# The head channels of a block brought to tokens by one DMA transpose in place of nine TensorE transposes

**Profiler page.** How to read it: one execution, slowest core, us unless ns; L and a number is a source line. 1 busy time by engine, 2 the same in 40 slices (tenths; PEclk the granted TensorE clock), 3 DMA queues, 4 the chain that set the end, 5 groups by cost and what they waited for, 6 DMA issues and landing times.

```text
span 3581.9 us, 59897 instructions; the slowest of 8 cores (3544.1 to 3581.9 us)
## 1 busy us (share of the span) xinstructions
PE 3498.5 (98%) x21610; PEld 1886.0 (53%) x21610; DVE 2331.7 (65%) x4218; ACT 1083.4 (30%) x1346; POOL 137.1 (4%) x260
## 2 busy tenths in 40 slices
PE   5999899999999999999999999999999999999999
PEld 4566555555555555555555555544444444444444
DVE  5445467777777777777777777774343666666666
ACT  4324334433434444334444444421111000000000
POOL 1000000000000000000000000000000000000000
PEclk8789999999999999999999999999999999999999
DMA  9478555656566666666666666657456988899785
GB/s 275 88 171 180 127 144 144 150 148 162 152 160 160 160 161 155 158 157 156 160 161 161 162 162 161 158 119 150 97 110 147 217 205 196 195 231 222 196 195 150
DMA packets 209918, 587.69 MB, mean 164 GB/s; under 512 B 23330, under 2 KB 99122, under 8 KB 167122
## 3 DMA queue, kind: packets, MB, share of 16 engines
q0 software_dynamic: 35440, 255.44, 38.3%
q1 hardware_dynamic: 163810, 303.15, 25.9%
q10 hardware_dynamic: 10368, 25.17, 2.1%
HBM read 751.96 MB, written 86.51 MB: 234 GB/s over the span
## 4 chain that ended last, share of the span: by engine, by line
PE 88%; DMA 5%; DVE 4%; issue 2%; ACT 1%; SPq 0%; DVEq 0%; ACTq 0%; POOLq 0%
PE bank L643 54%; PE bank L1034 28%; DMA xt<-x_oth 2%; DMA wr<-w_out_s 1%; DMA xt<-x_win 1%; PE bank L864 1%; DVE bst L1066 1%; PE bank L835 1%; PE bank L948 1%; PE bank L869 1%; PE bank L847 1%; DVE cacc L1105 1%; DMA ob<-xt_own 1%; DMA ob<-scr_o 0%; PE bank L879 0%
## 5 line engine op out<-in xcount | busy, mean ns | idle before, releaser
L643 PE MATMUL bank<-xn,wr 128*128 128x512 bf16 (+7 forms) x11936 | 2158.6, 339 | 4.4 <-issue 4.4
L643 PEld LDWEIGHTS bank<-xn,wr 128*128 128x128 bf16 x11936 | 1155.3, 99 | 871.0 <-issue 20.4
L1439 DVE TENSOR_TENSOR s<-wr 128x2048 bf16<-128x2048 bf16 x90 | 110.0, 1222 | 385.0 <-PE bank L1039 193.4
L1105 DVE SCALAR_TENSOR_TENSOR cacc<-hbc,convw_sb,cacc 128x1034 f32<-128x1034 f32 (+9 forms) x240 | 315.2, 1313 | 26.5 <-DVE cacc L1105 0.9
L1034 PE MATMUL bank<-x,wr 128*128 128x512 bf16 x1440 | 324.9, 380 | 4.8 <-DVE wr L1439 2.6
L1367 DVE SCALAR_TENSOR_TENSOR stt<-stt,eal,bank 128x64 f32<-128x64 f32 x896 | 212.0, 277 | 47.7 <-DVE stt L1367 0.5
L1034 PEld LDWEIGHTS bank<-x,wr 128*128 128x128 bf16 x1440 | 141.1, 98 | 176.5 <-issue 8.0
L1034 PE MATMUL bank<-px,wr 128*128 128x512 bf16 x960 | 214.3, 381 | 5.5 <-DVE wr L1439 3.6
L1034 PE MATMUL bank<-px,s 128*128 128x512 bf16 x960 | 214.5, 379 | 0.0
L1326 DVE TENSOR_SCALAR dd<-lbc,nacs 128x128 f32<-128x128 f32 x1024 | 206.4, 285 | 10.4 <-DMA lbc<-scr_acs 10.4
L1672 ACT ACT_TABLE_LOAD x72 | 92.4, 1283 | 378.2 <-DVE cacc L1105 378.2
(11 more groups left out here) (162 smaller groups left out, 3165.8 us busy)
## 6 DMA issues: line engine op xcount, KB each, us to landing
wr<-w_in_s POOLq DMA_DIRECT2D x145, 1024.0 KB, 10.3
lbc<-scr_acs SPq DMA_DIRECT2D x64, 1024.0 KB, 10.8
wr<-w_out_s POOLq DMA_DIRECT2D x64, 1024.0 KB, 11.1
wr<-w_ffn_s POOLq DMA_DIRECT2D x32, 1024.0 KB, 10.5
xt<-x_win SPq DMA_DIRECT2D x9, 2048.0 KB, 18.2
xt<-x_oth SPq DMA_DIRECT2D x8, 2048.0 KB, 12.7
gcb<-scr_G SPq DMA_DIRECT2D x64, 256.0 KB, 3.8
gcb<-scr_C SPq DMA_DIRECT2D x64, 256.0 KB, 4.3
```

The lines of the kernel that those rows point to most:

```text
L643: mm = pe.matmul(pb[:, 0:n], wr[i % 4][:, k * 128:(k + 1) * 128], xn[:, k * W + c0:k * W + c0 + n], start=(k == 0), stop=(k == 31 and extr ...
L1105: ve.scalar_tensor_tensor(cacc[:, 0:n], src[:, sh + k:sh + k + n], w[:, k:k + 1], cacc[:, 0:n], ALU.mult, ALU.add).then_inc(v_tap, 1)
L1439: ve.tensor_tensor(to, in0, in1, op).then_inc(v_s, 1)
```

**Starting point.**

| | us |
|---|---|
| time, median of 3 | 3565.62 |
| time of the profiled execution | 3583.44 |
| span of the profiled execution, slowest of 8 cores | 3581.9 |
| spans of the 8 cores | 3544.1 to 3581.9 |

**Task.**

```python
hs, Bx, Cx = jnp.split(silu(conv(hBC)), [INTER, INTER + G * N], axis=-1)   # 128 heads of 64 channels
X = (hs * dt[..., None]).reshape(b, nchunk, CH, H, P)                      # chunks of 128 tokens
decay_states = jnp.exp(A_cs[..., -1:] - A_cs)
states = jnp.einsum('bclhn,bclhp->bchpn', Bc * decay_states, X)
Y_diag = jnp.einsum('bclsh,bcshp->bclhp', M, X)
Y_off = jnp.einsum('bclhn,bchpn->bclhp', Cc, prev_states) * sdo[..., None]
y = Y_diag + Y_off + D * hs
out = x + out_proj(group_norm(y * silu(gate))) * silu(feed_forward(xn))
```

**Patch.** The nine transposes of each block on TensorE (into PSUM bank 2), their semaphore and their place in the steps go. SyncE issues one DMA transpose per block instead, from `hsT` into one of two new buffers `tk` (128 tokens x 9 chunks of 128 channels, bf16), once the silu of that block is done; it stands in SyncE's order between the load of `lbc` and the stores of `y` of the block before. VectorE then reads `tk` from SBUF in place of PSUM, in two operations of 1,024 elements a partition in place of four (640, 512, 384 and 512).

```diff
+        tk = [at(f"tk{i}", W, BF16, Z + 94752 + 2560 * i) for i in range(2)]
...
+        d_tk = sems("d_tk", 2)
...
                     sp.dma_start(out=lbc[:, :], in_=scr_acs[2 * b:2 * b + 2, :].rearrange("h t -> (h t)")
                                  .rearrange("(o f) -> o f", o=1).broadcast_to((128, 2048))).then_inc(d_lbc, 16)
+
+                    sp.wait_ge(a_conv, 17 + b)
+                    if b == 0:
+                        sp.wait_ge(t_q, 16)
+                    if b >= 2:
+                        sp.wait_ge(v_xdt, b - 1)
+                    sp.dma_start_transpose(out=tk[i][:, :].rearrange("t (c p) -> t c p", p=128), in_=hsT[i][:, :]
+                                           ).then_inc(d_tk[i], 16)
                 if b >= 1:
                     y_store(b - 1, 0)
                     y_store(b - 1, 1)
...
-            def transposes(b, part):
-
-                lo, n = (0, 5) if part == 0 else (5, 4)
-                pbf = bank[2][:, :].bitcast(BF16)
-                if part == 0:
-                    pe.wait_ge(a_conv, 17 + b)
-                if b > 0 or part == 1:
-                    pe.wait_ge(v_xdt, 2 * b + part)
-                for j in range(n):
-                    mm = pe.transpose(pbf[:, j * 128:(j + 1) * 128],
-                                      hsT[b % 2][:, (lo + j) * 128:(lo + j + 1) * 128], ident_sb[:, :])
-                mm.then_inc(t_x, 1)
-
             def states(b, part):
                 if part == 0:
-                    pe.wait_ge(v_xdec, 2 * b + 2)
+                    pe.wait_ge(v_xdec, b + 1)
                     pe.wait_ge(d_b[b % 2], 16 * (b // 2 + 1))
...
-                    pe.wait_ge(v_xdt, 2 * b + 2)
+                    pe.wait_ge(v_xdt, b + 1)
...
-                    if s == 0:
-                        transposes(b, 0)
-                    if s == 3:
-                        transposes(b, 1)
...
-            def scaled(b, dst, d0, m, src0, tab):
-                pbf = bank[2][:, :].bitcast(BF16)
-                return ve.tensor_tensor(
-                    dst[:, d0 * 128:(d0 + m) * 128].rearrange("s (c h p) -> s c h p", h=2, p=64),
-                    pbf[:, src0 * 128:(src0 + m) * 128].rearrange("s (c h p) -> s c h p", h=2, p=64),
-                    tab[:, :].rearrange("s (c h o) -> s c h o", h=128, o=1)[:, d0:d0 + m, 2 * b:2 * b + 2, :]
-                    .broadcast_to((128, m, 2, 64)), ALU.mult)
-
-            def tokens(b, part):
-                ve.wait_ge(t_x, 2 * b + part + 1)
-                if part == 0:
-                    if b > 0:
-                        ve.wait_ge(t_y, 2 * b)
-                    scaled(b, xdec, 0, 5, 0, decT).then_inc(v_xdec, 1)
-                    scaled(b, xdt, 0, 4, 1, dtT).then_inc(v_xdt, 1)
-                else:
-                    scaled(b, xdec, 5, 3, 0, decT).then_inc(v_xdec, 1)
-                    scaled(b, xdt, 4, 4, 0, dtT).then_inc(v_xdt, 1)
+            def tokens(b):
+
+                src = tk[b % 2][:, :].rearrange("s (c h p) -> s c h p", h=2, p=64)
+                ve.wait_ge(d_tk[b % 2], 16 * (b // 2 + 1))
+                if b > 0:
+                    ve.wait_ge(t_y, 2 * b)
+                for dst, c0, tab, done in ((xdec, 0, decT, v_xdec), (xdt, 1, dtT, v_xdt)):
+                    ve.tensor_tensor(
+                        dst[:, :].rearrange("s (c h p) -> s c h p", h=2, p=64), src[:, c0:c0 + 8, :, :],
+                        tab[:, :].rearrange("s (c h o) -> s c h o", h=128, o=1)[:, :, 2 * b:2 * b + 2, :]
+                        .broadcast_to((128, 8, 2, 64)), ALU.mult).then_inc(done, 1)
...
-                    tokens(b - 1, 0)
-                    tokens(b - 1, 1)
+                    tokens(b - 1)
```

More of the change, by code:

```diff
@@ L243, in build_nc @@
         t_bt, t_gp, t_rt = sem("t_bt"), sem("t_gp"), sem("t_rt")
-        t_x, t_st, t_y, t_ss = sem("t_x"), sem("t_st"), sem("t_y"), sem("t_ss")
+        t_st, t_y, t_ss = sem("t_st"), sem("t_y"), sem("t_ss")
         v_set, v_bn, v_mv, v_rec, v_sd, v_xn = (sem("v_" + n) for n in ("set", "bn", "mv", "rec", "sd", "xn"))
@@ L986, in seven @@
                         elif p == 2:
-                            pe.wait_ge(v_xdt, 128)
+                            pe.wait_ge(v_bt, 8)
                         elif p % 16 == 2:
```

**Outcome.** The kernel now needs 0.88% less time.

The time of the changed kernel is 0.9912 of the time before, with a 95% interval of 0.9882 to 0.9941. On the 3565.6 us of before that is about 3534 us, 31 us less. The fastest executions are 3531.2 us against 3565.0. (The medians of all executions, 3553.7 and 3585.8, hold disturbed ones as well and are not compared.) The profiled execution took 3533.2 us.

The account below looks back on a forecast made before the run. TensorE was taken to bound the blocks. Nine transposes leaving its stream save 0.50 us a block, 32 us over 64 blocks, with nothing for VectorE or the DMA: 3565.6 - 32 = 3534 us, range 3522 to 3640 us.

Parts of the forecast that it names:

- The bound: In the blocks TensorE is busy all 700 of 700 us at clock 1.00; what leaves its stream shortens the kernel equally.
- The size of the gain: In TensorE's stream, four transposes cost 0.22 us, 0.055 each; nine are 0.50 us a block, 32 us over 64 blocks.
- VectorE moves nothing: VectorE's scaling goes from four operations to two, about 2.6 us a block; VectorE has room, so no time changes.
- The new DMA is in time: The 288 KB DMA per block has 12.9 us to land; moving nearly like a load, it has some 4 us spare.
- The way to the other side: Transpose lands after 20 us, states wait 7 us a block, adding 450 us: about 3980 us; slower by over 2%: 0.30.
- one for one: TensorE's stream stands still for late states: 7 us a block over 64 blocks is priced at 450 us.

**Why the prediction was right.**

TensorE bounds the blocks, and the change takes nine small transposes out of its stream in each of them. Their place in that stream, 0.49 us a block, is the gain of 31 us.

**The bound.** The claim was that TensorE bounds the blocks, so that what leaves its stream shortens the kernel one for one. It held: in 700 us of the blocks TensorE was busy for 700.0 us before the change and 699.9 after.

**The size of the gain, 0.50 us a block and 32 us in all.** This was read off the distance between the start of four transposes and the start of the next large matmul, 0.22 us, and not off the busy time of the rows, 0.39 for four. Measured, the blocks are 0.49 us shorter each (30.7 us over 63 distances), and the kernel takes 0.9912 of its time (0.9882 to 0.9941), about 31 us less. The cause is shown by a run: with the nine transposes put back on TensorE as dead work, beside the new DMA and the new VectorE operations, the kernel took 0.9999 of the time before (0.9986 to 1.0012), and its blocks from first to last output took 1927.8 us, as before the change. The time saved is the place of nine small matmuls in TensorE's stream; the other parts of the change gave nothing.

**VectorE moves nothing.** The prediction priced the scaling at 2.6 us a block; it took 2.44 (two of 1.22 us). VectorE no longer waits for the transposes (154.7 us in the kernel before) but waits the longer for the states (107.5 us before, 232.7 after). Its idle time moved, and no gain came of it, as the run with the dead transposes shows.

**The new DMA is in time.** The prediction gave it 12.9 us and reckoned with a landing like that of a load, 8.6 us, so some 4 us to spare. It landed sooner, in 5.0 us (3.5 to 7.2), and VectorE waited once, 2.4 us, in the first block; TensorE never. The time it had was 12.4 us in the changed kernel, mostly because the states now come half a microsecond sooner. That a transpose moves nearly like a load was assumed and not read, since no row of the kernel before had a DMA transpose, and the prediction gave 0.30 to a slowdown of over 2%, its way to which was this step. Here the forecast was right by an assumption that came true. The Trainium skill's page "VectorE: DVE Perf Modes" (The three transpose paths) gives 1309 ns for a 128x128 bf16 transpose by DMA, which as an estimate from that page would be 11.8 us for nine in a row; here nine of them in one DMA landed in 5.0 us, so the squares don't add up one after the other. The Trainium skill's page "Advanced Engine Details and Errata" (X-Bar Transpose (TRN2)) says that such DMAs are as fast as plain ones; the trace agrees roughly: 288 KB in 5.0 us, where plain loads of 256 KB in the same kernel take 3.0 to 8.9 us by where they stand.

**The traffic costs nothing.** The DMA share in the blocks rose from 0.62 to 0.76. With each transpose made a second time, into a buffer that nobody reads, it was 0.80, and the ratio to the kernel before stayed at 0.9912 (0.9888 to 0.9936). The prediction's sum has no term for this traffic and gives no reason for leaving it out; the run shows that the term is nothing.

**The way to the other side was real, and its price was too low.** The prediction said that a late landing stops TensorE's stream one for one, and priced 7 us a block at 450 us. With the DMA moved behind the next block's loads TensorE waited 355.6 us (5.6 us a block) and the span grew by 465 us, because the granted clock fell behind the pauses (to 0.57 for 4 us behind one of 5.6 us) and the same matmuls were busy 115 us longer. The step that fell short is "one for one". How near this side lies shows in the run that made each transpose twice in a row and waited for the second: on the slowest core 6 late landings in 64 blocks cost TensorE 25.1 us of waiting, and its outputs took 1928.4 us, as before the change. Three of the eight cores, where TensorE waited under 2 us, kept the gain, and as the kernel's time is that of its slowest core, it was all gone (0.9998, 0.9979 to 1.0017).

**What to carry to other kernels.**

Price a small matmul by how far it pushes the next one in the stream, not by its busy time: 0.055 us against 0.10 here. When such work moves to a DMA whose transfer is short beside the time that it has (5.0 of 12.4 us here), its place in the issue order decides: work out from the trace when it can be issued and when the bound engine needs it, and keep it away from the issue of a large load. And count a stop of TensorE of some microseconds at more than its length: 355.6 us of them cost 465 us here.

**What the runs showed of the hardware.**

- The landing of a small load hangs on whether it is issued before or behind a weight slab. In the kernel before, in the stretch from 1,100 to 1,800 us (count, KB each, median us to landing), the slab is issued between the second and the third of these:

```profile
gcb<-scr_G SPq DMA_DIRECT2D x23, 256.0 KB, 3.4
gcb<-scr_C SPq DMA_DIRECT2D x23, 256.0 KB, 4.4
gcb<-scr_B SPq DMA_DIRECT2D x23, 256.0 KB, 9.0
...
n<-scr_n SPq DMA_DIRECT2D x23, 64.0 KB, 8.7
```

  Even 64 KB take 8.7 us there. The DMA transpose behaves likewise: 5.0 us when issued some 7 us ahead of the next slab, 9.2 us in the block where it was issued 0.07 us behind one. That the slab is the cause of the longer landings was read from these rows and not tested by moving the slab.
- Behind a pause of 4 to 6 us before the states TensorE ran for the first 3 to 4 us at a granted clock of 0.57, near the lower of its two levels (1.2 of 2.4 GHz). Behind the pause of 5.60 us it was back at 1.00 after 4 us, behind that of 4.38 us after 7 us, with 0.89 in between.
- The nine squares of one DMA transpose added 75,770 packets and 18.8 MB over 64 blocks (285,688 against 209,918 packets, 606.5 against 587.7 MB), about 248 bytes a packet. That is 36% more packets for 3% more bytes, and no time was lost by it.
